# Loading the first attention stacks in portions during the projections of a fused attention and FFN kernel

### What is the reference?

```python
x = hidden                                      # (2, 1024, 512)
qkv = clip(layernorm(x) @ Wqkv.T, -8, 8)
q, k, v = split(qkv)                            # 512 columns each
q, k = layer_norm(q, q_ln_w, q_ln_b), layer_norm(k, k_ln_w, k_ln_b)
scores = einsum('bqhd,bkhd->bhqk', q, k) / 4 + slope[h] * (pos_k - pos_q)
scores = where(pos_k <= pos_q, scores, -1e30)
out = einsum('bhqk,bkhd->bqhd', softmax(scores), v)
x = x + out @ Wout.T
W_q = sum(alphas * bases, axis=0)               # four bases of +1 and -1
x = x + layernorm(x) @ W_q.T
```

### What was edited?

The stacks of groups 0 and 1 were loaded in one piece behind step 14 of SP's tile steps. They are now loaded in four portions, behind steps 10, 11, 12 and 13: the first stacks of group 0, its second stacks, and the same for group 1. The first and the second stacks have a semaphore each; PE waits for the first before a group's maxima and for the second before its first entry. SP now issues the V tiles of groups 0 and 1 and the shift of group 0 ahead of step 17, which stores the parts of the last two tiles. GpSimd's loads of the bases move from the start of its attention steps (step -14) to step 14, and wait for the alphas instead of the first V tile.

```diff
-STACKS_AT = 14
-assert STACKS_AT - 2 >= TPB and STACKS_AT % 4 == 2
-STACK_LOADS = 2 * PAIR * 2 * NT + 2 * PAIR + PAIR
+STACKS_AT = 10
+assert STACKS_AT - 2 == TPB
+FIRST_LOADS = 2 * PAIR * (NT + 1)
+SECOND_LOADS = 2 * PAIR * NT + PAIR
+STEP_LOADS = 2 * PAIR
+BASES_AT = 14
...
+            def load_first(n):
+                for i, dst in ((0, first_q[n % STACKS]), (1, first_k[n % STACKS])):
+                    load_terms(n, i, dst, TERMS[:NT], first_loaded[n % STACKS])
+                    load_bias(n, i, dst, 0, BIAS_ROWS, first_loaded[n % STACKS])
+
+            def load_second(n):
+                loaded = second_loaded[n % STACKS]
+                for i, dst in ((0, second_q[n % STACKS]), (1, second_k[n % STACKS])):
+                    if n < STACKS:
                         for half in range(PAIR):
                             at = half * HALF_ROWS + SECOND_K
+                            sp.dma_start(dst[at:at + STEP_ROWS, :, :], step_rows[i]).then_inc(loaded, 16)
+                    load_terms(n, i, dst, TERMS[NT:], loaded)
+                load_bias(n, 1, second_k[n % STACKS], BIAS_ROWS, BIAS_ROWS + SHIFT_ROWS, loaded)
 
             def tile_step_and_stacks(s):
                 tile_step(s)
                 if s == STACKS_AT:
                     for i in range(2):
-                        sp.wait_ge(parts_stored[i], 12 * 16 * (STACKS_AT - 2) // 4)
+                        sp.wait_ge(parts_stored[i], 12 * 16 * TPB // 4)
                     sp.wait_ge(wqkv_ready, 3 * DC)
-                    for n in range(2):
-                        load_stack(n)
-
-            run_tiles(sp, tile_step_and_stacks, -1, TILES + 1)
+                    load_first(0)
+                if s == STACKS_AT + 1:
+                    load_second(0)
+                if s == STACKS_AT + 2:
+                    load_first(1)
+                if s == STACKS_AT + 3:
+                    load_second(1)
...
+            run_tiles(sp, tile_step_and_stacks, -1, TILES)
+            sp.wait_ge(v_done, TILES)
+            for n in range(2):
+                load_values(n)
+            load_shift(0)
+            run_tiles(sp, tile_step, TILES + 1, TILES + 1)
             projections_over()
...
             def load_bases():
 
-                pool.wait_ge(v_loaded[0], 16)
+                pool.wait_ge(alphas_loaded, 4 * 16)
...
-                if s == -EARLY:
+                if s == BASES_AT:
                     load_bases()
...
                 if TAKE_PLACE[m, half] == 0:
-                    pe.wait_ge(stack_loaded[n % STACKS], 16 * (4 + STACK_LOADS * (n // STACKS + 1)))
+                    pe.wait_ge(first_loaded[n % STACKS], 16 * FIRST_LOADS * (n // STACKS + 1))
...
                 if s % NE == 0:
+                    pe.wait_ge(second_loaded[n % STACKS], 16 * (STEP_LOADS + SECOND_LOADS * (n // STACKS + 1)))
                     pe.wait_ge(shift_loaded[n % 2], 64 * (n // 2 + 1))
```

More of the change, by code:

```diff
@@ L303, in build @@
         parts_stored = [sem(f"parts_stored{i}") for i in range(2)]
-        stack_loaded = [sem(f"stack_loaded{i}") for i in range(STACKS)]
+        first_loaded = [sem(f"first_loaded{i}") for i in range(STACKS)]
+        second_loaded = [sem(f"second_loaded{i}") for i in range(STACKS)]
         v_loaded = [sem(f"v_loaded{i}") for i in range(2)]
@@ L357, in run_groups @@
         def run_groups(eng, step):
-            run(eng, step, -2, GROUPS)
+            run(eng, step, 0, GROUPS)
         def run_outputs(eng, step):
@@ L416, in load_last_weights, with load_terms @@
                 sp.dma_start(wout_raw[:], wout_t.rearrange("(c p) o -> p c o", p=P)).then_inc(wout_loaded, 16)
[L418 to L423, removed]
+            def load_terms(n, i, dst, terms, loaded):
+                for half in range(PAIR):
+                    for r, term in enumerate(terms):
+                        at = half * HALF_ROWS + r * HD
+                        sp.dma_start(dst[at:at + HD, :, :],
+                                     parts_dram[i, term[i], half, n // GPB, n % GPB * HD:(n % GPB + 1) * HD]
+                                     ).then_inc(loaded, 16)
@@ new lines, in load_bias @@
+            def load_bias(n, i, dst, row, last, loaded):
+                for half in range(PAIR):
+                    at = half * HALF_ROWS + NT * HD
+                    sp.dma_start(dst[at:at + last - row, :, :], bias_rows[i, n % GPB, half, row:last]).then_inc(loaded, 16)
+            def load_first(n):
+                for i, dst in ((0, first_q[n % STACKS]), (1, first_k[n % STACKS])):
+                    load_terms(n, i, dst, TERMS[:NT], first_loaded[n % STACKS])
+                    load_bias(n, i, dst, 0, BIAS_ROWS, first_loaded[n % STACKS])
@@ L446, in tile_step_and_stacks, with load_values, load_shift, load_last_weights @@
                     for i in range(2):
-                        sp.wait_ge(parts_stored[i], 12 * 16 * (STACKS_AT - 2) // 4)
+                        sp.wait_ge(parts_stored[i], 12 * 16 * TPB // 4)
                     sp.wait_ge(wqkv_ready, 3 * DC)
-                    for n in range(2):
-                        load_stack(n)
-            run_tiles(sp, tile_step_and_stacks, -1, TILES + 1)
+                    load_first(0)
[5 more added lines that the diff above has]
+                    load_second(1)
+            def load_values(n):
+                sp.dma_start(v_sb[n % 2][:], v_dram.rearrange("b g k p n -> (b g) k p n")[n]
+                             .rearrange("k p n -> p k n")).then_inc(v_loaded[n % 2], 16)
+            def load_shift(n):
+                sp.wait_ge(shift_ready, n + 1)
+                for r, part in ((0, shift_hi), (1, shift_lo)):
+                    for half in range(PAIR):
+                        row = half * HALF_ROWS + NT * HD + r
+                        sp.dma_start(second_q[n % STACKS][row:row + 1, :, :].rearrange("p a t -> p (a t)"),
+                                     part[n % 2][half * PAIR * TPB:(half + 1) * PAIR * TPB, :]
+                                     ).then_inc(shift_loaded[n % 2], 16)
+            run_tiles(sp, tile_step_and_stacks, -1, TILES)
[4 more added lines that the diff above has]
+            run_tiles(sp, tile_step, TILES + 1, TILES + 1)
             projections_over()
+            def load_last_weights():
+                for k in range(4):
+                    sp.dma_start(alpha_sb[:, k, :], alphas[k:k + 1, :].partition_broadcast(P)).then_inc(alphas_loaded, 16)
+                sp.dma_start(wout_raw[:], wout_t.rearrange("(c p) o -> p c o", p=P)).then_inc(wout_loaded, 16)
             def group_step(s):
@@ L460, in group_step @@
                         sp.wait_ge(scored, NE * (n - STACKS + 1))
-                    load_stack(n)
+                    load_first(n)
+                    load_second(n)
                 n = s + 1
[L464 to L468, removed]
+                if 2 <= n < GROUPS:
+                    sp.wait_ge(pv_done, NU * (n - 1))
+                    load_values(n)
                 if s == 0:
@@ L478, in group_step @@
                 n = s + 1
[L479 to L486, removed]
+                if 1 <= n < GROUPS:
+                    load_shift(n)
                 if s == GROUPS - 2:
@@ L605, in bases_arrived @@
                     pool.wait_ge(bases_loaded, 4 * 16)
-                    pool.wait_ge(alphas_loaded, 4 * 16)
             def sum_bases(c):
```

### What did one profiled run look like?

The page is one execution under the profiler, slowest core; times in us unless marked ns, Lnnn a source line. Parts: engine busy times, 40 slices in busy tenths (PEclk is TensorE's granted clock), DMA queues, the critical chain, the costliest instruction groups (busy, mean ns, idle before and its releaser), DMA issues.

```text
span 769.7 us, 16038 instructions
## 1 busy us (share of the span) xinstructions
PE 695.8 (90%) x6096; PEld 413.0 (54%) x6096; DVE 574.6 (75%) x990; ACT 415.4 (54%) x855; POOL 313.2 (41%) x403
## 2 busy tenths in 40 slices
PE   4999999966736999999999999999999999399998
PEld 3888888851313444544444444445444442278886
DVE  6899899856926788888988888888889830075764
ACT  4233233321025778777877777787778877222221
POOL 1477677781030452642632633213311321644450
PEclk9999999995558899999999999999999999799999
DMA  8235555564686234333433343343334201445442
GB/s 279 83 101 162 159 161 162 145 170 141 183 198 186 66 98 125 99 93 104 132 90 102 112 119 91 98 127 92 108 94 125 63 23 36 111 121 155 134 136 83
DMA packets 102828, 93.64 MB, mean 122 GB/s; under 512 B 12408, under 2 KB 82680, under 8 KB 102752
## 3 DMA queue, kind: packets, MB, share of 16 engines
q1 hardware_dynamic: 100640, 90.52, 40.5%
q0 software_dynamic: 2112, 2.10, 1.2%
HBM read 57.44 MB, written 33.82 MB: 119 GB/s over the span
## 4 chain that ended last, share of the span: by engine, by line
PE 62%; SPq 15%; DMA 6%; DVE 5%; issue 5%; ACT 4%; POOL 2%; DVEq 0%; POOLq 0%; ACTq 0%
PE ps L1068 22%; PE ps L1103 19%; SPq L400 8%; PE ps L1049 6%; PE ps L983 4%; PE ps L985 4%; PE ps L984 4%; SPq L433 4%; ACT probs L752 3%; DMA x_in<-in_x 2%; PE ps L1045 2%; PE ps L991 1%; DVE qk_stat L867 1%; DMA wout_raw<-in_wout_t 1%; DVE qk L863 1%
## 5 line engine op out<-in xcount | busy, mean ns | idle before, releaser
L922 DVE TENSOR_REDUCE stats<-ps 128x1 f32<-128x512 f32 (+3 forms) x608 | 363.5, 657 | 82.9 <-PE ps L1049 81.0
L752 ACT ACTIVATE probs<-ps 128x512 f32<-128x512 f32 (+2 forms) x640 | 313.8, 558 | 113.4 <-PE ps L1068 108.0
L1068 PE MATMUL ps<-first_q,first_k 54*128 54x512 bf16 (+3 forms) x768 | 211.1, 330 | 30.3 <-DMA second_q<-shift_lo 16.1
L1049 PE MATMUL ps<-first_k,first_q 54*128 54x128 bf16 (+3 forms) x1152 | 221.7, 284 | 14.4 <-issue 11.3
L1068 PE MATMUL ps<-second_q,second_k 64*128 64x128 bf16 (+4 forms) x1152 | 212.7, 274 | 0.0
L649 POOL TENSOR_SCALAR_AFFINE_SELECT probs<-probs 128x256 f32<-128x256 f32 x256 | 103.1, 409 | 158.9 <-ACT probs L752 153.7
L1103 PE MATMUL ps<-probs,v_sb 128*32 128x512 f32 (+3 forms) x1536 | 164.8, 502 | 0.9 <-issue 0.4
L1068 PEld LDWEIGHTS ps<-first_q,first_k 54*128 54x128 bf16 x768 | 60.1, 94 | 177.1 <-ACT probs L752 135.3
L1049 PEld LDWEIGHTS ps<-first_k,first_q 54*128 54x128 bf16 x1152 | 92.7, 96 | 39.2 <-DVE stats L922 17.3
L1068 PEld LDWEIGHTS ps<-second_q,second_k 50*128 50x128 bf16 (+1 forms) x1152 | 98.8, 95 | 23.4 <-issue 2.7
L983 PE MATMUL ps<-wqkv_hi,xt_hi 128*128 128x512 f32 x192 | 77.0, 401 | 0.0
(11 more groups left out here) (79 smaller groups left out, 784.4 us busy)
## 6 DMA issues: line engine op xcount, KB each, us to landing
parts_dram<-parts SPq DMA_DIRECT2D x96, 128.0 KB, 2.2
v_dram<-v_ext SPq DMA_DIRECT2D x16, 512.0 KB, 3.4
v_sb<-v_dram SPq DMA_DIRECT2D x16, 512.0 KB, 4.3
o_dram<-o_sb SPq DMA_DIRECT2D x32, 256.0 KB
first_q<-parts_dram SPq DMA_DIRECT2D x96, 64.0 KB
first_k<-parts_dram SPq DMA_DIRECT2D x96, 64.0 KB
second_q<-parts_dram SPq DMA_DIRECT2D x96, 64.0 KB
second_k<-parts_dram SPq DMA_DIRECT2D x96, 64.0 KB
```

Source lines behind the costliest of these rows:

```text
L752: act.activation(weights, scores, ACT.Exp, scale=SCALE).then_inc(exp_done, 1)
L922: dve.tensor_reduce(to, scores, AX.X, ALU.max).then_inc(max_taken, 1)
L1049: last = pe.matmul(ps[:, bank, r * cols:(r + 1) * cols], first_q[n % STACKS][rows, hp, i * P:(i + 1) * P], first_k[n % STACKS][rows, hp, k ...
L1068: return pe.matmul(ps[:, bank, r * cols + first:r * cols + last], stack_k[n % STACKS][rows, heads[r] // PAIR, kb * P:(kb + 1) * P], stack_ ...
```

### How fast was the old version?

| | before |
|---|---|
| time, median of 3 (lowest to highest) | 770.5 us (769.95 to 771.71) |
| the profiled execution's own time / its span | 771.41 / 769.7 us |
| PE / DVE / ACT / GpSimd busy | 90% / 75% / 54% / 41% |
| mean granted TensorE clock | 0.949 |
| PE busy in 160:180, 200:210, 210:220, 240:250 us | 8.32, 7.77, 0.00, 4.07 us |
| granted clock in 160:180, 180:220, 220:230, 240:260 us | 0.75, 0.50, 0.60, about 0.75 |

### Did it help?

The kernel now needs 0.63% less time.

| | before | after |
|---|---|---|
| median of 6 runs (lowest to highest) | 770.56 us (769.95 to 771.86) | 765.96 us (764.40 to 767.77) |
| ratio, with its 95% interval | 1 | 0.9937 (0.9918 to 0.9956) |
| the profiled execution's own time / its span | 771.41 / 769.7 us | 766.37 / 764.6 us |
| mean granted TensorE clock | 0.949 | 0.951 |

The account below looks back on a forecast made before the run. Two waits were taken as the bound: PE's first scores (stack 0, then GpSimd's block) and ACT's output weights. Gaining 1.8 us at the weights less 1 for the bases gave -0.8 us: 769.7 us, range 765.5 to 775.0.

Parts of the forecast that it names:

- both waits: Between projections and steady attention: PE idle for stack 0 until 177.9 us, scores at 224.6; ACT 5.2 us for output weights.
- the forecast's own sum, 0.8 us: Whole kernel: output weights there at 246 us against 247.8, a gain of 1.8, less 1 us for the bases.
- The portions delay the last input tile by 7.5 us, and PE idles some 8 us: In the projections: one second portion, 18 transfers at about 0.41 us, goes ahead of the last input tile.
- Another 2.5 us go to half clock: End of the projections: after idling, PE runs a few us at half clock; last product about 176, maxima end about 204.
- Scores start 12 us earlier: First attention scores: without GpSimd's block the shift goes at 206 us instead of 218, and scores start at about 213.
- The gain stops at the output weights: Behind the first shift: 8.4 us last parts, 2.2 landing, 18.1 to the weights' issue at 237; ACT waits about 16.
- Landing 9 us, and 1 us lost to the bases: Output weights: 9 us to land, so there at 246 us; bases loaded at the same time may take back 1 us.

### Why the prediction had the direction and both waits, and too small a gain

The change made the kernel 4.6 us faster, from 770.56 to 765.96 us, ratio 0.9937 (0.9918 to 0.9956). 769.7 us was forecast, with 0.38 for faster by over 0.2%, 0.27 for no difference and 0.35 for slower. So the direction was hardly more than a guess: the forecast's own sum, 0.8 us, counted as no difference, and 0.38 stood against 0.35 for slower. The measured time is only 0.5 us inside the range (765.5 to 775.0).

The main cause: the first scores of the attention start 17.0 us earlier (207.6 us instead of 224.6), and 10.3 of these 17 us are given back at the output weights, for which ACT now waits 15.5 us instead of 5.2. Of the 17.0 us, 13.4 come from GpSimd, which no longer loads the bases between the high and the low part of the first shift (0.3 us between the two instead of 13.7), 1.2 from maxima that end earlier and the rest from a shift that lands faster. What reaches the end is how much earlier SP comes to the output weights: it issues them at 233.0 us instead of 238.7, and ACT goes on at 241.5 instead of 247.8. The kernel before with nothing but the loads of the bases moved took 764.3 us, ratio 0.9913 (0.9885 to 0.9940), although its stacks loaded as late as ever. Its first scores start at 215.7 us, 8 us later than in the changed kernel, but the last parts are by then off SP's list, and the output weights are issued at 232.0 us. The changed kernel with the bases put back took 765.4 us, since V, issued ahead of the last parts, lets GpSimd be through 8.6 us before the shift needs it. So moving V and moving the bases do the same thing, and one of them is enough (V's move was run only together with the portions). The early portions are not where the gain comes from. In the changed kernel the maxima end only 1.2 us earlier than before (201.6 us instead of 202.9), since the portions delay the projections by 7.9 us. With the stacks in one piece behind step 14 again the changed kernel took 764.1 us, ratio 0.9904 (0.9885 to 0.9924): there PE waited for the first stacks alone, on their own semaphore, and started the maxima at 170.2 us, against 177.9 in the kernel before. Early portions do pay when they don't stand in front of an input tile: with only the second portion moved behind it the kernel took 758.5 us, 5.6 us less than with one piece, since SP then has the stacks behind it when the shift is ready.

Point by point:

- *The portions delay the last input tile by 7.5 us, and PE idles some 8 us.* The delay is right: DVE came to the tile 7.75 us later. The idle time is too long by 1.4 us: PE stood 6.6. The forecast took it that DVE had no time to spare there. But in the kernel before, the DVE result that now holds PE (`rest`) was ready at 145.2 us and PE began its transposes only at 146.7, so some 1.3 us of the delay cost nothing. With the second portion issued behind the input tile the kernel took 758.5 us, ratio 0.9838 (0.9822 to 0.9853).
- *Another 2.5 us go to half clock, so the last projection ends at 176 and the maxima at 204.* Too large as well: about 1.3 us went. The granted clock was at 0.66 in 150 to 160 us, and in this time PE stood idle until 153.1. Behind that its transposes took 1.94 and 1.06 us instead of 1.09 and 0.60, and the first three products 0.77, 0.63 and 0.49 us, then 0.39 as ever. The last product ended at about 173.6 us, a loss of 7.9 us and not 10.5. The maxima ended 28.0 us after it, just as forecast, and so the shift was issued at 203.4 and not 206. These two terms are the first that were off.
- *Scores start 12 us earlier.* 17.0. 2.6 of the difference are the two points above. The other part is that the shift's own transfers landed in 1.8 us; in the kernel before they took 4.6 to 5.0. The forecast had kept the old distance from shift to scores. In the kernel before, SP's own queue was empty at that time (its last transfer, the V tile, had landed by 214.4 us and the shift was issued at 218.1), but GpSimd's 2 MB of bases, issued from 214.4 to 217.6 us, took 4.3 to 7.0 us to land and were still under way. The Trainium skill, "DMA: Bandwidth & Descriptors", section "Issuing engines are not separate DMA queues", says that transfers started by different engines run on the same 16 DMA engines and interleave. The trace agrees (4.6 to 5.0 us beside the bases against 1.8 with nothing else under way). Bases are not the only load that does this: with the stacks in one piece the shift stood right behind 1 MB of V on SP's own queue, with no bases near, and took 3.8 to 4.9 us.
- *The gain stops at the output weights, 28.7 us of SP's list behind the shift.* Right in kind: ACT waited 15.5 us where about 16 were forecast. The list took 26.9 us (from 206.1 to 233.0), 1.8 less than the sum: 7.9 us instead of 8.4 for the parts, 1.7 instead of 2.2 for their landing, 0.4 for group 1's V tile, which no longer stood in it (the forecast kept it, though the change moves it ahead of the shift), and the rest in the stacks and alphas (17.2 us instead of 17.7).
- *Landing 9 us, and 1 us lost to the bases.* 8.6 and nothing: GpSimd waited for the alphas until 239.2 and its loads began 2.3 us before the weights were there.

Together ACT went on at 241.5 us and not at 247: 2.4 us because the shift was out at 206.1 and not 208.5, 1.8 from the list and 1.4 from the landing and the bases (the forecast had rounded its sum by 0.2). Apart from the delay of the input tile (7.5 us for 7.75), every term that was off was off to the slow side. With all of them at their measured size the sum would have been 6.2 us of gain and not 0.8. Of these 6.2 us the profile shows 5.1 at the end; 1.2 us went in one longer issue gap of GpSimd at the start of the output stage (3.8 us instead of 2.6), which the runs don't explain.

That the distance to the end is fixed holds in every kernel run. From the high shift of group 2 to the end of the span it is 491 to 494 us in all nine profiles, while that shift lies between 264.7 us (second portion behind the input tile) and 277.9 us (before). So the whole gain is made ahead of it.

What the forecast did not see is that the output weights are not the only wait there. Taking that wait away gained nothing clear. With the weights issued ahead of the last parts the kernel took 767.2 us, as the stacks of group 2 came 13.6 us later (2 of them by an execution that was late from the start) and PE waited 10.8 us for them. With ACT's copies of the weights a group later it took 769.9 us, since GpSimd, waiting for the alphas at the new place of the bases, held the masks that PE's products wait for (12.6 us). With the bases back at their old place as well it took 763.1 us (760.4 to 765.1), against 765.4 us with the bases back alone, and PE stood 10.6 us until group 1's shift had landed behind the weights. The new place of the bases is thus a block of its own, hidden as long as ACT waits for the weights. Whether any order of SP's list would free the stretch was not tried.

### What carries over to other kernels?

A wait that goes away is worth only the distance to the next wait behind it: write down the whole list of the in-order queue from the moved transfer to the next thing that an engine needs, and sum that. An engine that has to issue or wait for a load in its program order holds all that stands behind it, here a shift of 4 KB or a mask; place such loads where the engine has nothing due, and look for what the new place holds back. Transfers put into the gaps of a busy issue queue have to go behind the load that the pipeline needs next, not ahead of it: that order alone was worth about 7 us here, against 4.6 us for the change as it was made.

### What was not expected of the hardware?

- A 4 KB transfer close behind 2 MB (1 MB of alphas, 1 MB of output weights) on the same queue landed after 6.4 to 7.8 us; right behind 1 MB of V after 3.8 to 4.9 us; with nothing under way after 1.8 us.
- After 6.6 us without work PE lost about 1.3 us to its clock: the granted clock was 0.66 over 150 to 160 us, the transposes took 1.94 and 1.06 us instead of 1.09 and 0.60, and about three products were drawn out before the length of 0.39 us was back. At the output weights, after 16.0 us without work, it was at 0.55 over 240 to 250 us.
- The maxima ran almost wholly at half clock (granted 0.50 from 180 to 210 us in both kernels). In the changed kernel PE came to them without a pause and its first four products took 0.61 us, against 1.04 us in the kernel before. Then it stood 2.4 us for DVE, and the next four took 2.40 us. At half clock PE still kept DVE busy for 9.96 to 10.00 of every 10 us in 190 to 210 us.
